# A two-layer graph network with an expert layer: more chunks fetched row by row, and the work between chunks placed anew

## The diff under test

- Six chunks a layer instead of five go row by row through SyncE, and four more through ScalarE, which issues two rows at each chunk of its list. The row indices are read into 32 registers at a time instead of 8. GpSimd gathers 303 chunks a layer instead of 308.
- A block's transpose and self step stand 16 chunks earlier, with three PSUM banks for block sums instead of two, and three for chunk sums instead of four. The bias matmul becomes two of the type fp32r, with the bias split into a high and a low part.
- The 16 weight steps of block 18 are spread over the last six chunks of the layer; those of block 19 follow.
- Gating takes the rows of x before normalisation, two chunks after they are added; mean and standard deviation are put into the scores afterwards. The batches are 6, 6, 5 and 3 blocks instead of 6, 6, 4 and 4.
- The split weights of the experts lie in separate tiles, and the row tiles lie where the second weights come later.

```diff
-SUMS = 4
+SUMS = 3
...
-SINGLE = (62, 122, 182, 242, 302)
-GATHERED = tuple(c for c in range(CHUNKS) if c not in SINGLE)
+SINGLE = (54, 106, 158, 210, 262, 309)
+BY_ACT = (76, 150, 224, 298)
+GATHERED = tuple(c for c in range(CHUNKS) if c not in SINGLE + BY_ACT)
 PLACE = {c: n for n, c in enumerate(GATHERED)}
-INDICES = 8
+INDICES = 32
+AT_ONCE = 2
...
-BATCHES = ((0, 6), (6, 12), (12, 16), (16, 20))
+BATCHES = ((0, 6), (6, 12), (12, 17), (17, 20))
...
 def turn_after(b):
-    return min(b * PER_BLOCK + 8, CHUNKS - 5)
+    return max(2, b * PER_BLOCK - 8)
 
 
 def self_after(b):
-    return min(b * PER_BLOCK + 12, CHUNKS - 2)
+    return max(6, b * PER_BLOCK - 4)
 
 
 def w_steps_after(b, u):
 
-    first, slots = closes(b) + 2, STEPS_OF if b < NK - 2 else 8
+    first, slots = (closes(b) + 2, STEPS_OF) if b < NK - 2 else (closes(b) + 1, CHUNKS - closes(NK - 2) - 1)
...
+def added_after(b):
+    return finish_after(b) + 2
...
-        block_sum = [bank[2 + i][:, 0:D] for i in range(2)]
+        block_sum = [bank[i][:, 0:D] for i in (2, 3, 7)]
...
             def route(j, nth=0):
+                for k in range(*BATCHES[j]):
+                    if nth or k >= NK - 2:
+                        take_x(k, nth)
                 square_root(j, nth)
-                for k in range(*BATCHES[j]):
-                    take_normed(k, nth)
+                nc.scalar.activation(other_table[:, :], ones[0:1, 0:1], ACT.Exp)
                 exponentials(j, nth)
...
+            def fetch_rows(l, i, p0):
+
+                if p0 == 0:
+                    act.wait_ge(L[l]["table_in"], (6 if l == 0 else NK) * 16)
+                    if i >= 2:
+                        act.wait_ge(L[l]["summed"], BY_ACT[i - 2] + 1)
+                if p0 % INDICES == 0:
+                    act.load(registers, act_src[p0:p0 + 1, i, :])
+                for p in range(p0, p0 + AT_ONCE):
+                    row = act.snap(registers[p % INDICES], min_val=0, max_val=N - 1)
+                    act.dma_start(act_single[p:p + 1, i % 2, :], table[l][bass.ds(row, 1), :])\
+                       .then_inc(act_single_in[i % 2], 16)
...
                 for u in range(CHUNKS):
+                    for i, c in enumerate(BY_ACT):
+                        first = BY_ACT[i - 1] + 2 if i else 4
+                        if 0 <= u - first < P // AT_ONCE:
+                            fetch_rows(l, i, (u - first) * AT_ONCE)
...
+                    for k in range(NK - 2) if l == 1 else ():
+                        if u == added_after(k) + 1:
+                            take_x(k)
...
-                nc.tensor.matmul(block_sum[b % 2], ones[0:1, 0:P], gnn_bias[:, l, :], start=False, stop=False)\
+                nc.tensor.matmul(block_sum[b % len(block_sum)], ones_r[:, :], gnn_hi[:, l, :], start=False, stop=False)
+                nc.tensor.matmul(block_sum[b % len(block_sum)], ones_r[:, :], gnn_lo[:, l, :], start=False, stop=False)\
                     .then_inc(S["self_done"], 1)
...
+            def turn_x(k, nth=0):
+
+                pe.wait_ge(L[1]["evicted"], nth * NK + k + 1)
+                pe.wait_ge(L[1]["cols_in"], nth * NK + turned_until(min(added_after(k) + 1, CHUNKS) if not nth else CHUNKS)[0])
                 if nth or k:
-                    pe.wait_ge(normed_in, nth * NK + k)
+                    pe.wait_ge(x_taken, nth * NK + k)
                 for h in range(H):
-                    last = nc.tensor.transpose(turned_bank[1][:, h, :], f_rows[:, k, h * 128:(h + 1) * 128], ident[:, :])
-                last.then_inc(normed_turned, 1)
+                    last = nc.tensor.transpose(turned_bank[1][:, h, :], x_rows[:, k, h * 128:(h + 1) * 128], ident[:, :])
+                last.then_inc(x_turned, 1)
...
+                    for k in range(NK - 2) if l == 1 else ():
+                        if c == added_after(k) + 1:
+                            turn_x(k)
+                        if c == added_after(k) + 2:
+                            gate(k)
...
-                for b in range(NK - 2, NK):
-                    for u in range(CHUNKS, CHUNKS + 2 * PER_BLOCK):
-                        for w in w_steps_after(b, u):
-                            weight_step(S, l, b, w)
+                for w in range(W_STEPS):
+                    weight_step(S, l, NK - 1, w)
...
                 if step == 0:
-                    dve.wait_ge(gate_in, 2 * 16)
                     dve.wait_ge(gate_used, nth * NK + k1)
-                    V.tensor_tensor(lgs[0], gate_bank[:, k0:k1, :], gate_b[:, None, :].to_broadcast(wide), ALU.add)
+                    V.tensor_tensor(lgs[1], gate_sum[:, None, :].to_broadcast(wide), along(mean[1][:, k0:k1]), ALU.mult)
+                    dve.drain()
+                    V.tensor_tensor(lgs[0], gate_bank[:, k0:k1, :], lgs[1], ALU.subtract)
+                elif step == 1:
+                    dve.drain()
+                    V.tensor_tensor(lgs[0], lgs[0], along(inv_std[1][:, k0:k1]), ALU.mult)
+                    dve.drain()
+                    V.tensor_tensor(lgs[0], lgs[0], gate_b[:, None, :].to_broadcast(wide), ALU.add)
...
+            def route_all(j, nth=0):
+
+                k0, k1 = BATCHES[j]
+                for step in range(NORM_STEPS + CHOICE_STEPS):
+                    route(j, step, nth)
+                    if step == NORM_STEPS + 2:
+                        normalise(1, k0).then_inc(normed, 1)
+                    if step == NORM_STEPS + 8:
+                        for k in range(k0 + 1, k1):
+                            normalise(1, k).then_inc(normed, 1)
```

More of the change, by code:

```diff
@@ L100, in finish_after, with turned_until, normalised_after @@
     return closes(b) + PER_BLOCK
+def added_after(b):
+    return finish_after(b) + 2
 def batch_at(j):
-    return finish_after(BATCHES[j][1] - 1) + 2
-def gated_at(j):
-    return batch_at(j) + 9 + BATCHES[j][1] - BATCHES[j][0]
+    return added_after(BATCHES[j][1] - 1)
 EARLY_BATCHES = range(len(BATCHES) - 1)
 LATE_BATCH = len(BATCHES) - 1
-assert all(gated_at(j) + 14 < CHUNKS for j in EARLY_BATCHES)
+assert all(batch_at(j) + 18 < CHUNKS for j in EARLY_BATCHES)
 assert all(finish_after(b) < opens(b + HELD) for b in range(NK - HELD))
+NORM_STEPS, CHOICE_STEPS = 6, 13
 def routing_chunk(j, step):
[L119 to L126, removed]
+    return batch_at(j) + (1, 1, 2, 4, 4, 5, 6, 6, 7, 9, 9, 10, 11, 12, 12, 15, 16, 16, 17)[step]
+def turned_until(chunk):
+    return (sum(turn_after(b) <= chunk for b in range(NK)), sum(added_after(k) < chunk for k in range(NK - 2)))
+def normalised_after(k):
+    j = next(j for j in EARLY_BATCHES if k < BATCHES[j][1])
+    return batch_at(j) + 13 + k - BATCHES[j][0]
 def build(nc, io, out):
@@ L168, in build @@
         gnn_bias = sb("gnn_bias", [1, 2, D])
+        gnn_hi, gnn_lo = sb("gnn_hi", [1, 2, D], R32), sb("gnn_lo", [1, 2, D], R32)
+        ones_r = sb("ones_r", [1, P], R32)
         stats = sb("stats", [P, NK, 6])
@@ L182, in build @@
         carry = sb("carry", [P, 2, EXPERTS])
+        gate_sum = sb("gate_sum", [P, EXPERTS])
+        other_table = sb("other_table", [1, 1])
         turned_rows = sb("turned_rows", [128, 2, H, P])
[L184 to L187, removed]
+        turned_x = sb("turned_x", [128, 2, H, P])
         slot_info = [sb(f"slot_info{v}", [SLOT_TILE, SLOT_TILES, 2], U32) for v in range(2)]
         w_raw = sb("w_raw", [128, FT * D * 2])
-        w_hi, w_lo = sb("w_hi", [128, FT * D * 2], R32), sb("w_lo", [128, FT * D * 2], R32)
+        w1_parts = [sb(f"w1_{part}", [128, FT * D], R32) for part in ("hi", "lo")]
+        with nc.sbuf_tensor("until_experts", [128, FT * D], F32) as until_experts:
+            pass
+        w2_parts = [sb(f"w2_{part}", [128, FT * D], R32) for part in ("hi", "lo")]
+        single = until_experts[:, 0:2 * D].rearrange("p (i d) -> p i d", i=2)
+        pass_sums = until_experts[0:WIN, 2 * D:3 * D]
+        act_single = until_experts[:, 3 * D:5 * D].rearrange("p (i d) -> p i d", i=2)
+        at = 5 * D
+        act_src = until_experts[:, at:at + len(BY_ACT) * INDICES].bitcast(I32)\
+            .rearrange("p (i n) -> p i n", n=INDICES)
+        at += len(BY_ACT) * INDICES
+        single_src = until_experts[:, at:at + len(SINGLE) * INDICES].bitcast(I32)\
+            .rearrange("p (i n) -> p i n", n=INDICES)
         def in_turn(stack, name, shape, dt=F32):
@@ L227, in build @@
         mid_lo = sb("mid_lo", [128, FT, SLOTS], R32)
[L229 to L233, removed]
+        first_hi, first_lo = (w[:, :].rearrange("p (h f) -> p h f", h=H) for w in w1_parts)
+        second_hi, second_lo = (w[:, :].rearrange("p (t d) -> p t d", t=FT) for w in w2_parts)
         def held(b):
@@ L248, in build @@
         before_bank = bank[0][:, NK * EXPERTS:NK * EXPERTS + 6 * EXPERTS].rearrange("p (k e) -> p k e", e=EXPERTS)
+        gate_sum_bank = bank[0][:, D - EXPERTS:D]
         edges_in, gate_in, bias_in, gnn_bias_in = sem("edges_in"), sem("gate_in"), sem("bias_in"), sem("gnn_bias_in")
```

(117 more changed lines are left out.)

50 lines of the change are left out of this document (22 added, 28 removed).

## The program it belongs to

```python
# x: (2500, 256); 40000 edges, sorted by dst; 8 edge types; 8 experts
def _rgcn_layer(x, W, self_w, b, src, dst, edge_type, num_nodes):
    xW = jnp.einsum('ni,rio->rno', x, W)
    msg = xW[edge_type, src]
    agg = jax.ops.segment_sum(msg, dst, num_segments=num_nodes)
    return agg + x @ self_w + b

h = relu(_rgcn_layer(_layernorm(x), W1, self_w1, b1, ...))
x = x + _rgcn_layer(h, W2, self_w2, b2, ...)
t = _layernorm(x)
probs = softmax(t @ gate_w + gate_b); idx = argmax(probs)      # one expert per row, limited places
buf[idx, pos] = t
y = relu(buf @ w1[e] + b1[e]) @ w2[e] + b2[e]                  # for each expert e
x = x + y[idx, pos] * (prob * kept)
```

## Where the time went without the edit

| | before |
|---|---|
| median of 3 runs, us | 1050.5 (1049.52 to 1051.67) |
| profiled execution, us | 1051.07 |
| its span in the trace, us | 1049.3 |
| TensorE busy, us (share) | 893.8 (85%) |
| VectorE busy | 587.7 (56%) |
| ScalarE busy | 219.6 (21%) |
| GpSimd busy | 652.2 (62%) |
| chain that ended last | PE 47%, POOL 21%, DMA 15%, issue 13%, DVE 3% |
| row transfers single<-table | 1280 of 1.0 KB, on SyncE's queue 29 ns for the address and 225 ns for the issue each |

### Its profile

How to read it: one execution, slowest core, us unless ns; L and a number is a source line. 1 busy time by engine, 2 the same in 40 slices (tenths; PEclk the granted TensorE clock), 3 DMA queues, 4 the chain that set the end, 5 groups by cost and what they waited for, 6 DMA issues and landing times.

```text
span 1049.3 us, 20350 instructions
## 1 busy us (share of the span) xinstructions
PE 893.8 (85%) x5192; PEld 770.5 (73%) x5192; DVE 587.7 (56%) x1733; ACT 219.6 (21%) x321; POOL 652.2 (62%) x695
## 2 busy tenths in 40 slices
PE   1597997998897999788899997989999946999992
PEld 1476786887776877676786786878777745999992
DVE  6744454454543644244475665455656423789994
ACT  4001111111111212101111121012112013566561
POOL 3677777777777777277777777777777720031223
PEclk9989899898998999869899999999999966999996
DMA  8334635435436444133434435434444412645630
GB/s 263 119 108 119 188 113 154 153 112 144 117 113 223 119 115 145 37 107 113 143 109 118 144 113 148 113 113 112 117 114 116 155 40 76 199 138 167 187 93 19
DMA packets 73909, 133.66 MB, mean 127 GB/s; under 512 B 18280, under 2 KB 49034, under 8 KB 73785
## 3 DMA queue, kind: packets, MB, share of 16 engines
q0 software_dynamic: 32784, 85.78, 28.5%
q1 hardware_dynamic: 35022, 40.89, 12.5%
q10 hardware_dynamic: 5979, 5.60, 1.6%
HBM read 113.09 MB, written 22.48 MB: 129 GB/s over the span
## 4 chain that ended last, share of the span: by engine, by line
PE 47%; POOL 21%; DMA 15%; issue 13%; DVE 3%; DVEq 1%; ACT 0%; SPq 0%; POOLq 0%; ACTq 0%
POOL ring L483 20%; PE bank L780 14%; DMA ring<-table,src_rows 13%; PE bank L810 12%; PE bank L935 5%; PE bank L936 4%; PE bank L937 4%; PE bank L798 2%; PE bank L800 2%; DMA rows<-in_x 1%; DVE accum L1142 1%; PE bank L829 1%; PE bank L959 1%; PE bank L944 1%; PE bank L821 1%
## 5 line engine op out<-in xcount | busy, mean ns | idle before, releaser
L483 POOL DMA_INDIRECT ring<-table,src_rows x616 | 586.6, 952 | 215.3 <-issue 197.9
L780 PEld LDWEIGHTS bank<-hot,ring 128*128 128x128 f32 x2464 | 365.2, 203 | 168.1 <-DMA ring<-table,src_rows 124.9
L780 PE MATMUL bank<-hot,ring 128*128 128x112 f32 x2464 | 406.7, 294 | 82.2 <-DMA ring<-table,src_rows 68.0
L1142 DVE TENSOR_TENSOR accum<-bank,accum 128x224 f32 x626 | 245.1, 392 | 367.0 <-PE bank L780 334.8
L810 PE MATMUL bank<-weights,accum 128*128 128x256 f32 x1280 | 378.3, 394 | 0.1
L810 PEld LDWEIGHTS bank<-weights,accum 128*128 128x128 f32 x1280 | 209.6, 197 | 7.4 <-DVE accum L1142 0.3
L1138 DVE TENSOR_SCALAR hot<-key_iota,key 128x112 f32<-128x112 f32 x626 | 181.8, 293 | 0.1
L530 POOL DMA_INDIRECT out<-y_out,slot_info x32 | 36.0, 1125 | 136.7 <-DVE y_out L1339 129.7
L606 ACT ACTIVATE accum<-empty_rows 128x2048 f32<-128x2048 f32 x37 | 70.8, 1914 | 188.4 <-PE bank L810 180.1
L588 ACT ACTIVATE turned_rows<-bank 128x256 f32<-128x256 f32 x40 | 15.4, 384 | 221.3 <-PE bank L789 204.5
L593 ACT ACTIVATE rows<-bank 128x256 f32<-128x256 f32 x20 | 7.7, 385 | 246.6 <-PE bank L810 246.6
(11 more groups left out here) (162 smaller groups left out, 627.6 us busy)
## 6 DMA issues: line engine op xcount, KB each, us to landing
single<-table SPq DMA_DIRECT2D x1280, 1.0 KB
w_raw<-in_L_ffn_w SPq DMA_DIRECT2D x16, 1024.0 KB, 6.2
ring<-table,src_rows POOLq DMA_INDIRECT x616, 2.8
dispatched<-empty_rows SPq DMA_DIRECT2D x16, 393.5 KB
weights<-in_L_gnn_W SPq DMA_DIRECT2D x4, 1024.0 KB, 7.5
slot_rows<-dispatched SPq DMA_DIRECT2D x8, 392.0 KB
slot_res<-dispatched SPq DMA_DIRECT2D x8, 392.0 KB
table<-rows ACTq DMA_DIRECT2D x19, 128.0 KB
```

The costliest lines, as they stand in the source:

```text
L483: pool.indirect_dma_start(ring[:, q, :], None, table[l], bass.IndirectOffsetOnAxis(ap=src_rows[:, c:c + 1], axis=0),).then_inc(L[l]["slot" ...
L780: last = nc.tensor.matmul(chunk_sum[c % SUMS][:, h, :], rows_in[:, h * 128:(h + 1) * 128], hot[:, c % HOTS, :], start=True, stop=True)
L1142: return V.tensor_tensor(at, chunk_sum[u % SUMS].rearrange("c h (r n) -> c h r n", r=R), at, ALU.add)
```

## A guess before measuring

The prediction took GpSimd's gathers to bound both layers, with TensorE's weight steps left at each layer's end. Its terms, 12.6 + 5 + 6.5 = 24 us saved, gave 1027 us, between 1018 and 1039.

## Measured

Change in run time: +1.0%.

| | before | after |
|---|---|---|
| median, us | 1051.09 (1049.52 to 1051.87) | 1061.59 (1059.29 to 1064.16) |
| ratio, 95% interval | | 1.0102 (1.0075 to 1.013) |
| span of the profiled execution, us | 1049.3 | 1060.6 |
| first gather of layer 1 / of layer 2, at us | 31.7 / 437.8 | 31.9 / 458.8 |
| last gather of layer 2, at us | 824.4 | 839.9 |

The kernel became 10.5 us slower. The table says where: the first layer took 21 us more (426.9 against 406.1 from its first gather to the next layer's), while the second layer's gathers took 5.5 us less and what follows them 4.2 us less.

A forecast was written before the change was run, and what follows sets the result against it.

The forecast's parts named there:

- GpSimd sets the pace: Both layers: GpSimd's gathers follow each other at some 1.26 us, with no slack per chunk until a layer's end.
- ten gathers less are worth 12.6 us: Both layers: five chunks per layer taken from GpSimd, ten in all, save 10 x 1.26 = 12.6 us.
- The failing step: SyncE's and ScalarE's queues: rows cost about 0.25 us each; ScalarE gets some 260 us and has room, busy 219.6 of 1049.3.
- Two layer ends, 5 us: Each layer's end: some six of block 18's weight matmuls now run among the last chunks, saving 2.5 us a layer.
- the gating, 6.5 us: Behind layer 2: scores begin about 5 us earlier beside the statistics; one row block less to dispatch saves 1.3 us.
- the denser weight steps: Last chunks of a layer: denser weight steps may leave TensorE behind and take back some of the gain; no size given.
- Four chunks a layer on ScalarE: ScalarE's queue, both layers: 8 x 128 rows, some 260 us, within the ten chunks taken from GpSimd at 1.26 us each.
- The rival named: Gathers: small row transfers slow each by 0.06 us, 606 x 0.06 = 36 us lost, about 1063 us; chance of slower 0.07.
- the sum that was forecast: Whole kernel: fewer gathers, layer ends and gating together save 12.6 + 5 + 6.5 = 24 us.

## Review

### Why the prediction was wrong

The main cause of the slowdown is SyncE's queue, which was given more row transfers than it can issue in time. In the first layer it needed 67.1 us for each of six chunks (37.5 to 440 us): 62.9 for the rows and their index reads, the rest for other transfers in its list and for a first read that took up to 5.7 us. The gathers' pace left it 63, and 56 before the last chunk. TensorE's waits for the rows grew from 5.4 to 13.4 us, in all 53.3 us in five waits, and the last of them, for chunk 309, held the layer until 440.32 us, 24 us after the last gather had been issued. In the second layer, where SyncE's list has fewer other transfers, the six took 64.4 us each and no wait for them shows. With the old five chunk numbers put back and nothing else, the kernel took 1034.4 us instead of 1061.6; with the six chunk numbers alone put into the kernel before, it took 1126.1; with the six kept but issued in half as many transfers of two rows, every second row then a copy of its neighbour, 1029.0.

- **GpSimd sets the pace, and ten gathers less are worth 12.6 us.** The bound of the kernel before was read rightly, and a gather's cost was right (1.25 us from one to the next, before and after). What was wrong is that it would stay the bound: in the first layer SyncE took its place, and putting ScalarE's four chunks back on GpSimd then changed nothing (1061.7 us).
- **The failing step: rows cost "about 0.25 us of queue time" each, and there is room.** The 0.25 us were the sum of two records, 225 ns for the transfer and 29 for its address. From one transfer to the next it took 0.42 us, and 2.1 us more for each read of 32 indices, 0.49 us a row in all. The trace of before had the whole: 67.62 us for one chunk of 128 rows, where 0.25 us a row gives 32. The prediction also asked only whether ScalarE had room. SyncE had had 71 us of work per 74 us; at a spacing of 52 chunks it would have had to be done in 63.
- **Two layer ends, 5 us, and the gating, 6.5 us.** The sum held, one of its terms did not: with the old five chunks and none for ScalarE, the kernel took 1039.7 us, 11.3 less than before. The first layer gave 3.1 us of 2.5 forecast, the gating 7.0 of 6.5 (22.3 to 15.3 us from the last weight matmul to the dispatch). The second layer's end gave 0.3 of 2.5: fewer matmuls were left, but TensorE came to them later behind the last gather, as the prediction had warned of the denser weight steps.
- **Four chunks a layer on ScalarE.** Where SyncE keeps up they gave 5.3 us (1039.7 to 1034.4), not 8 x 1.25 = 10. The second layer's gathers kept 4.2 us; in the first layer the last gather came 4.9 us earlier, but the gap from there to the next layer grew from 18.4 to 21.0 us. In that gap TensorE is the limit: with ScalarE's chunks it was busy without a break from 400 us to the end of the layer's weight matmuls at 429.2, 17 us after the last gather had been issued at 411.8. Gathers that end earlier do not shorten that work.
- **The rival named, small transfers slowing the gathers.** It did not happen: a gather's median from issue to landing is 2.9 us after and 2.8 before, and their spacing is unchanged. That its 1063 us lies near the measured 1061.6 is coincidence; the many small transfers did the harm by the time of their issue, not by slowing the gathers.

With half the issues on SyncE the kernel was 24.1 us faster than before, just the sum that was forecast. So the forecast was one for a kernel whose SyncE keeps up; that it is met to the microsecond is in part luck. ScalarE's eight gathers gave 5.3 us of 10, while going from SyncE's old five chunks to the six with half the issues gave some 8 us (16.5 to 24.1 under the kernel before), where two gathers less were worth 2.5. What the rest of these 8 us is stays open.

The Trainium skill bears on the failing step. Its page "Perfetto Trace Analysis", in the section on DMA instructions with hardware descriptor generation, says that the profiled window of such an instruction begins after decoding and the wait for semaphores. This trace does not contradict it: of the 0.42 us from one transfer to the next, 0.12 lay in no record; that this is decoding or a wait is not shown. The page "DMA: Bandwidth & Descriptors", under "Latency and other measured facts", gives about 600 ns as the floor of a register read from a tensor; here a read of 8 indices took 786 ns and one of 32 took 2130, so that reading 32 at a time brought a chunk's rows only from 68.4 to 62.9 us, all reads included.

### What to carry to other kernels

A queue that issues many small transfers is an engine with a throughput of its own: take the time from one issue to the next from the trace, not the instruction's recorded duration, and compare the sum for one tile with the time until that tile is needed, at the pace the kernel will have after the change. A prefetch that is 6% too slow (67.1 us against 63) does not cost 6%: here its lateness added up from tile to tile, with waits of 5.4, 9.6, 12.2 and 13.4 us, and the last one, near the end of the layer, was paid in full. When work is moved off the bottleneck, ask of each engine that receives it, those that issue transfers included, how near it already was to being one.

### What the runs showed of the hardware

ScalarE's row transfers did not slow SyncE's beside them: the first chunk's 128 rows took SyncE 60.82 us with ScalarE's chunks and 60.82 without, and the median record is 225 ns in both. On ScalarE it is 234 ns; no run has ScalarE's transfers without SyncE's.

A late chunk costs TensorE more than its wait. The stretches of the change around its wait for chunk 262, the last three after it (us, busy time and records of PE, PEld, DVE, ACT and POOL, granted clock, DMA share, GB/s):

```profile
355.00:359.00 4.00, 4.00 (x29) 3.74 (x29) 2.72 (x10) 0.00 (x0) 3.09 (x4) 1.00 0.40 119
373.20:374.40 1.20, 1.18 (x5) 1.19 (x6) 0.00 (x0) 0.00 (x0) 0.90 (x2) 0.50 0.91 284
374.40:376.20 1.80, 1.80 (x7) 1.44 (x6) 0.76 (x2) 0.00 (x0) 1.50 (x2) 0.50 0.94 290
376.20:380.00 3.80, 3.80 (x20) 3.49 (x20) 1.15 (x4) 0.38 (x1) 0.32 (x1) 0.67 0.28 88
```

After an idle time of 13.42 us the granted clock was 0.50, that is 1.2 of 2.4 GHz, and it was back at the full rate only in the course of the last stretch. The four matmul records of the chunk took 1.19 us, where 0.59 us is what a chunk took at the full clock.
